# VectorE's copy of a half's PV result one row maximum later, and TensorE's next PV products one step later

## The chip, the cores and the metric

The kernel runs on 1 core of one Trainium2 chip. The metric is the device time of one execution in microseconds (us), the median of several runs. Engines: TensorE (PE; PEld is its weight load), VectorE (DVE), ScalarE (ACT), GpSimd (POOL) and SyncE (SP), which issues the DMAs.

## The reference

One transformer layer on x of shape (4, 1024, 128), bfloat16: attention with 16 heads of 64, then a mixture of experts. The change touches the attention part only.

```python
q, k, v = split_heads(x @ Wq.T + bq), split_heads(x @ Wk.T + bk), split_heads(x @ Wv.T + bv)
q, k = _apply_rope(q, k)
scores = jnp.einsum('bhqd,bhkd->bhqk', q, k) * scale        # 4 x 16 heads, 1024 x 1024 each
attn = jax.nn.softmax(scores, axis=-1)
out = jnp.einsum('bhqk,bhkd->bhqd', attn, v)
x = _layernorm(x + out.transpose(0, 2, 1, 3).reshape(B, S, 1024) @ Wo.T + bo)
x = _layernorm(x + ffn(x))     # 8 experts of 128, top 2 by sigmoid router, and a shared expert of 512
```

## The kernel before

Attention runs over 64 heads (4 batches of 16), `g` = 0 to 63, in a loop that each engine has in its own program; semaphores tie the programs together. Each engine works strictly in its written order, and a wait stops all that is behind it.

The scores of a head are made twice. Once for the row maxima: for each of 8 blocks of 128 queries, TensorE makes a pair of products of 512 columns into one of two ring buffers (`score_mm`, L370) and VectorE reduces the 128 x 1024 block to its maxima (`row_max`, L676). These run 13 blocks (`LEAD`) ahead of the head in hand. And once transposed, for the exponentials: in 16 steps `s`, TensorE makes a product of 128 keys x 512 queries (L446) into one of three PSUM slots, with the maxima already subtracted by an extra row of `q_aug`, and ScalarE takes the exponential into one of 8 buffers of `prob` (L930). Steps 0 to 7 are the first half of the queries, 8 to 15 the second. For each step there are 4 PV products (`pv_mm`, L398: 128 weights columns of `prob`, 65 columns of `vt`, the last of which gives the row sums) that add up, over the 8 steps of a half, in one PSUM bank `pO`. A half's result is copied out by VectorE (`copy_out`, L684), after both halves come the reciprocals of the sums (L688), and GpSimd multiplies (`scale`, L1002).

What sets the order around the change:

- TensorE, step `s` of head `g`: the L446 product, once ScalarE has freed its slot (it waits for the evictions up to three entries back). In even steps then `scores()`, the pair for block `8 * g + s // 2 + LEAD`, which waits until VectorE has done the maximum two blocks before. In odd steps `products()`. Then in some steps an extra product into the same three slots (`odd_product`): for the q or k of a later head in steps 0 and 2 (L378), for v in step 5 (L384), the transposition of the maxima in step 8 (L393). In even steps `products()` stands last.
- `products()` looks up two tables by `kt` = `s % 8`. `PV_AT` gives the PV products of the half in hand, `PV_LATE` those of the half before (its products 5, 6 and 7 in steps 0, 1 and 2 of the next half). Product 0 waits until VectorE has copied the half before out of `pO` (`out_copied`).
- VectorE, head `g`: 8 maxima `u` = 0 to 7. A copy waits until all 8 steps' PV products of its half are done (`pv_done`). The second half's copy of head `g - 1` stands behind maximum 0, the reciprocals behind maximum 1, the first half's copy of head `g` behind maximum 4.
- ScalarE: 16 exponentials per head, and between them the evictions of the extra products: two of q or k (L901), one of v (L896), one of the transposed maxima (L894). An exponential waits until the PV products that read its `prob` buffer 8 steps ago are done.
- GpSimd rotates the later heads' q and k and scales the results; a scaling waits for the reciprocals (`rec_done`).

Of the kernel before, what the change touches and what calls it, by code (L numbers as in the profile page):

```python
# [50 lines left out]

PV_AT = {5: (0, 1), 6: (2,), 7: (3, 4)}
PV_LATE = {0: (5,), 1: (6,), 2: (7,)}


# [57 lines left out]
def build(nc, a, out):  # L115

    ctx = ExitStack()
    with ctx:
# [248 lines left out]
        def _(pe):  # L367
# [27 lines left out]
            def pv_mm(par, h, qh, kt):  # L395

                for q in range(4):
                    mm = pe.matmul(o_view[:, q, :], prob[:, kt, q * P:q * P + P], vt[:, par, kt, h, :],  # L398
                                   start=(kt == 0 and q == 0), stop=(kt == KT - 1), skip_group_check=True)
                mm.then_inc(pv_done, 1)  # L400
# [35 lines left out]
            for g in range(NB * NH):  # L436
                par, h = g // 2 % 2, g % 2
                extra = odd_products(g)
                for s in range(16):
# [21 lines left out]
                    def products():  # L461

                        if g or qh:
                            of = g if qh else g - 1
                            for k in PV_LATE.get(kt, ()):
                                pe.wait_ge(e_done, entry(of, 8 * (1 - qh) + k) + 1)
                                pv_mm(of // 2 % 2, of % 2, 1 - qh, k)
                        for k in PV_AT.get(kt, ()):
                            if k == 0 and (g or qh):
# [172 lines left out]
        def _(dve):  # L642
# [30 lines left out]
            def row_max(r, hp, q, count):  # L673

                dve.wait_ge(score_full, count)
                dve.tensor_reduce(nmax[:, hp, q:q + 1], ring[:, r, :], AX.X, ALU.max,  # L676
                                  negate=True).then_inc(max_done, 1)

            def copy_out(g, hp, half, first):

                dve.wait_ge(pv_done, g * 16 + half * 8 + 8)
                if half == 0 and not first:
                    dve.wait_ge(scaled, g - 1)
                dve.tensor_copy(o_sum[:, hp, 4 * half:4 * half + 4, :], o_view).then_inc(out_copied, 1)  # L684

            def reciprocals(g, hp):
                dve.wait_ge(out_copied, g * 2 + 2)
                dve.reciprocal(recip[:, hp, :], o_sum[:, hp, :, DH]).then_inc(rec_done, 1)  # L688
# [4 lines left out]
            for g in range(NB * NH):  # L693
                for u in range(KT):
                    m = 8 * g + u + LEAD
                    if m < NB * NH * KT:
                        row_max(m % 2, m // KT % 2, m % KT, m + 1)
                    if u == 0 and g:
                        copy_out(g - 1, (g + 1) % 2, 1, False)
                    if u == 1 and g:  # L700
                        reciprocals(g - 1, (g + 1) % 2)
                    if u == 4:
                        copy_out(g, g % 2, 0, g < 2)
            copy_out(NB * NH - 1, 1, 1, False)
            reciprocals(NB * NH - 1, 1)
# [422 lines left out]
```

## Time and profile before

| what | value |
|---|---|
| median of 3 runs | 943.62 us (943.08 to 944.17) |
| profiled execution | 944.93 us, span from first to last instruction 943.1 us |
| busy in that span | PE 889.5 us (94%), DVE 866.8 (92%), ACT 735.0 (78%), POOL 494.4 (52%) |
| the attention heads | from about 46 us to 685 us of the span |
| granted TensorE clock, mean | 0.98 (1.00 during the heads) |

A page of the profile gives busy times by engine and by line; the waits view sums the idle time of an engine ahead of a line by what ended it; the timeline lists instructions in order of time, with neighbours of one line merged (xN), so that "4.61 ... x4" is the time from the start of the first to the end of the last. Instructions of one engine overlap a little, the next one's start lying ahead of the end of the one before. Line numbers (L684) are those of the kernel before.

### The profile page before, as it was taken

How to read it: one execution, taken by the hardware profiler on the slowest of the kernel's cores; microseconds unless marked ns; L12 is line 12 of the kernel's file. 1: busy time of each engine (PE TensorE's matmuls, PEld its weight loads, DVE VectorE, ACT ScalarE, POOL GpSimd, SP SyncE). 2: the span in 40 equal slices, each digit the busy share in tenths (PEclk: the TensorE clock that was granted, in tenths of full speed). 3: DMA queues.
4: the chain of work that ended last, by engine and by line, in shares of the span. 5: the costliest groups of instructions: out<-in, count | busy, mean ns of one | idle time of the engine just before them, and what ended most of it. 6: DMA issues, size and time to landing. Idle time of an engine off the chain costs nothing.

```text
span 943.1 us, 22737 instructions
## 1 busy us (share of the span) xinstructions
PE 889.5 (94%) x8425; PEld 563.6 (60%) x8425; DVE 866.8 (92%) x1423; ACT 735.0 (78%) x1415; POOL 494.4 (52%) x352
## 2 busy tenths in 40 slices
PE   4999999999999999999999999999988799999995
PEld 1355555555555555555555555555557669999995
DVE  6999999999999999999999999999937699999997
ACT  2599999999999999999999999999987643333330
POOL 2787767777676666776766677776052100000001
PEclk8799999999999999999999999999999899999998
DMA  6342222222222222222222222222110000000000
GB/s 168 96 107 71 57 57 48 57 46 47 49 56 57 57 49 56 47 47 46 57 53 57 52 58 47 47 47 46 24 35 2 2 1 13 12 13 12 12 12 23
DMA packets 26752, 43.46 MB, mean 46 GB/s; under 512 B 8466, under 2 KB 12562, under 8 KB 26514
## 3 DMA queue, kind: packets, MB, share of 16 engines
q1 hardware_dynamic: 26642, 42.01, 19.0%
q8 instruction: 67, 1.10, 0.5%
q14 instruction: 43, 0.35, 0.1%
HBM read 6.08 MB, written 2.10 MB: 9 GB/s over the span
## 4 chain that ended last, share of the span: by engine, by line
PE 61%; DVE 19%; ACT 9%; issue 8%; POOL 1%; DMA 1%; POOLq 0%; SPq 0%; DVEq 0%; ACTq 0%
PE pE L446 17%; PE ring L370 15%; DVE nmax L676 11%; PE pO L398 9%; ACT prob L930 8%; PE pE L604 4%; PE ring L604 4%; DVE o_sum L684 3%; PE pO L617 3%; PE pE L617 3%; PE ring L617 3%; PE pE L378 1%; POOL rstd L1072 1%; DVE xT L753 1%; DVE arena L780 1%
## 5 line engine op out<-in xcount | busy, mean ns | idle before, releaser
L676 DVE TENSOR_REDUCE nmax<-ring 128x1 bf16<-128x1024 f32 x512 | 604.7, 1214 | 6.0 <-PE ring L370 5.5
L930 ACT ACTIVATE prob<-pE 128x512 bf16<-128x512 f32 x1024 | 546.3, 613 | 32.5 <-PE pE L446 23.5
L446 PE MATMUL pE<-qk_aug 128*128 128x512 bf16 x1024 | 377.7, 382 | 9.2
L370 PE MATMUL ring<-qk_aug 128*128 128x512 bf16 x1024 | 311.3, 386 | 15.5 <-DMA qk_aug<-qk_rope 6.1
L398 PEld LDWEIGHTS pO<-vt,prob 128*128 128x128 bf16 x4096 | 215.9, 98 | 127.8 <-ACT prob L930 0.6
L398 PE MATMUL pO<-vt,prob 128*128 128x65 bf16 x4096 | 249.7, 193 | 0.4 <-ACT prob L930 0.4
L1022 POOL TENSOR_TENSOR qk_rope<-qk_cos,qk_swap 128x1024 bf16<-128x1024 bf16 x62 | 131.6, 2123 | 149.6 <-DMA qk_aug<-qk_aug 115.9
L1010 POOL TENSOR_TENSOR qk_cos<-qk_raw,cos 128x1024 bf16<-128x1024 bf16 x62 | 131.7, 2123 | 40.6 <-ACT qk_raw L901 28.7
L370 PEld LDWEIGHTS ring<-qk_aug 128*128 128x128 bf16 x1024 | 93.4, 98 | 99.2 <-DVE nmax L676 40.9
L1015 POOL TENSOR_TENSOR qk_swap<-qk_swap,sin 128x1024 bf16<-128x1024 bf16 x62 | 131.6, 2124 | 6.3 <-DMA qk_swap<-qk_raw 6.3
L446 PEld LDWEIGHTS pE<-qk_aug 128*128 128x128 bf16 x1024 | 94.8, 97 | 65.1 <-ACT prob L930 39.4
L1070 POOL TENSOR_TENSOR var<-mv,eps 128x4 f32<-128x4 f32 x16 | 3.2, 201 | 216.5 <-DVE mv L814 182.1
L901 ACT ACTIVATE qk_raw<-pE,bcol 128x512 bf16<-128x512 f32 x120 | 83.3, 694 | 3.6 <-PE pE L378 0.8
L1002 POOL TENSOR_TENSOR arena<-o_sum,recip 128x512 bf16<-128x512 f32 x64 | 66.9, 1045 | 29.6 <-DVE recip L688 29.6
L684 DVE COPY o_sum<-pO 128x260 f32<-128x260 f32 x128 | 54.8, 428 | 29.9 <-PE pO L398 23.7
L986 ACT ACTIVATE prob<-ring 128x512 f32<-128x512 f32 x48 | 28.7, 597 | 55.6 <-PE ring L604 55.6
L986 ACT ACTIVATE prob<-pE 128x512 f32<-128x512 f32 x48 | 28.7, 597 | 55.5 <-PE pE L604 55.5
L378 PE MATMUL pE<-xT,wqkv 128*128 128x512 bf16 x120 | 45.7, 381 | 0.0
L604 PE MATMUL pE<-x1T,w_hi 128*128 128x512 f32 x96 | 43.1, 449 | 0.8 <-DVE arena L780 0.4
L604 PE MATMUL ring<-x1T,w_hi 128*128 128x512 f32 x96 | 42.2, 439 | 0.4 <-DVE arena L780 0.4
L896 ACT ACTIVATE vt<-pE 128x512 bf16<-128x512 f32 x62 | 40.1, 647 | 0.0
L604 PE MATMUL pE<-x1T,w_lo 128*128 128x512 f32 x96 | 38.6, 403 | 0.0
(107 smaller groups left out, 840.8 us busy)
## 6 DMA issues: line engine op xcount, KB each, us to landing
qk_swap<-qk_raw SPq DMA_DIRECT2D x128, 128.0 KB, 2.3
qk_aug<-qk_rope SPq DMA_DIRECT2D x128, 128.0 KB, 2.3
out_dram<-arena SPq DMA_DIRECT2D x8, 256.0 KB, 2.3
raw_w<-in_w_upT SPq DMA_DIRECT2D x4, 384.0 KB, 3.6
qk_aug<-nmax_t SPq DMA_DIRECT2D x64, 2.0 KB
xtok<-in_xtok SPq DMA_DIRECT2D x1, 1024.0 KB
qk_aug<-qk_aug SPq DMA_DIRECT2D x62, 2.0 KB, 1.9
xT<-in_xT SPq DMA_DIRECT2D x1, 768.0 KB, 5.7
```

The source lines that it names most:

```text
L370: mm = pe.matmul(ring[:, r, half * 512:half * 512 + 512], q_aug[:, par, h, q * P:q * P + P], k_aug[:, par, h, half * 512:half * 512 + 512] ...
L398: mm = pe.matmul(o_view[:, q, :], prob[:, kt, q * P:q * P + P], vt[:, par, kt, h, :], start=(kt == 0 and q == 0), stop=(kt == KT - 1), ski ...
L446: pe.matmul(pE[:, at % SLOTS, :], k_aug[:, par, h, kt * P:kt * P + P], q_aug[:, par, h, qh * HALF:qh * HALF + HALF], start=True, stop=True ...
L604: mm = pe.matmul(H[c % 2][k], (w_hi, w_lo)[part][:, b, :], x1T[:, bass.ts(G, 512)], start=(part == 0), stop=(part == 1))
L617: mm = pe.matmul(o, hid[:, gp, blk, u * P:u * P + P], w3[:, blk, :], start=(part < 2 or b == 0), stop=(part < 2 or b == 3), skip_group_che ...
L676: dve.tensor_reduce(nmax[:, hp, q:q + 1], ring[:, r, :], AX.X, ALU.max, negate=True).then_inc(max_done, 1)
L684: dve.tensor_copy(o_sum[:, hp, 4 * half:4 * half + 4, :], o_view).then_inc(out_copied, 1)
L901: act.activation(qk_raw[:, k, half * 512:half * 512 + 512], pE[:, slot, :], ACT.Identity, bias=bcol[:, k:k + 1]).then_inc(e_done, 1)
L930: act.activation(prob[:, s % PBUF, :], pE[:, at % SLOTS, :], ACT.Exp, scale=SCALE).then_inc(e_done, 1)
L1010: pool.tensor_tensor(qk_cos[:, k, :], qk_raw[:, k, :], cos[:], ALU.mult).then_inc(cos_done[k], 1)
L1015: pool.tensor_tensor(qk_swap[:, k, :], qk_swap[:, k, :], sin[:], ALU.mult).then_inc(sin_done[k], 1)
L1022: pool.tensor_tensor(qk_rope[:, k, :], qk_cos[:, k, :], qk_swap[:, k, :], ALU.add).then_inc(rope_done[k], 1)
```

## The change

Two tables of places are changed. In TensorE's program the PV products 0 and 1 of a half are issued at `kt` = 6 in place of 5, in front of product 2. As `kt` = 5 is an odd step and `kt` = 6 an even one, they now stand behind that step's L446 product and its pair of score products. In VectorE's program both copies and the reciprocals stand one row maximum later: the second half's copy of the head before behind maximum 1 (it was 0), the reciprocals behind maximum 2 (1), the first half's copy behind maximum 5 (4). No instruction is added or taken away.

```diff
-PV_AT = {5: (0, 1), 6: (2,), 7: (3, 4)}
+PV_AT = {6: (0, 1, 2), 7: (3, 4)}
 PV_LATE = {0: (5,), 1: (6,), 2: (7,)}
...
                     if m < NB * NH * KT:
                         row_max(m % 2, m // KT % 2, m % KT, m + 1)
-                    if u == 0 and g:
+                    if u == 1 and g:
                         copy_out(g - 1, (g + 1) % 2, 1, False)
-                    if u == 1 and g:
+                    if u == 2 and g:
                         reciprocals(g - 1, (g + 1) % 2)
-                    if u == 4:
+                    if u == 5:
                         copy_out(g, g % 2, 0, g < 2)
```

## Rows read from the trace of the kernel before

**Rows 1.** Busy us of PE, PEld, DVE, ACT, POOL; granted clock, DMA share, GB/s.
```profile
46.00:680.00 634.00, 618.09 (x6242) 346.85 (x6238) 615.44 (x668) 603.16 (x1208) 439.39 (x298) 1.00 0.24 54
```

**Rows 2.** Waits, 100 to 700 us: us in total, times, longest us.
```profile
PEld ring L370 <- DVE nmax L676: 26.4, 63, 0.5
...
DVE o_sum L684 <- PE pO L398: 18.7, 57, 3.3
...
ACT prob L930 <- PE pE L446: 18.0, 57, 0.4
```

**Rows 3.** Chain of work that ended last, one head: start us, us, what.
```profile
409.15 0.43 DVE o_sum L684
409.58 1.14 DVE nmax L676
410.77 0.60 PE ring L370 x2
```

**Rows 4.** Timeline of VectorE, 399 to 410 us: start us, us, engine, line, operation, count.
```profile
399.02 4.61 DVE L676 TENSOR_REDUCE nmax<-ring 128x1 bf16<-128x1024 f32 x4
403.82 0.43 DVE L684 COPY o_sum<-pO 128x260 f32<-128x260 f32 x1 [0.19 <-PE pO L398]
404.16 1.22 DVE L676 TENSOR_REDUCE nmax<-ring 128x1 bf16<-128x1024 f32 x1
405.30 0.19 DVE L688 RECIPROCAL recip<-o_sum 128x8 f32<-128x8 f32 x1
405.40 3.64 DVE L676 TENSOR_REDUCE nmax<-ring 128x1 bf16<-128x1024 f32 x3
409.15 0.43 DVE L684 COPY o_sum<-pO 128x260 f32<-128x260 f32 x1
409.50 4.61 DVE L676 TENSOR_REDUCE nmax<-ring 128x1 bf16<-128x1024 f32 x4
```

**Rows 5.** The same, from 408.5 us, so that one maximum stands alone.
```profile
407.82 1.23 DVE L676 TENSOR_REDUCE nmax<-ring 128x1 bf16<-128x1024 f32 x1
```

**Rows 6.** Timeline of TensorE's matmuls, 400 to 411 us.
```profile
400.29 0.60 PE L370 MATMUL ring<-qk_aug 128*128 128x512 bf16 x2
...
401.53 0.59 PE L370 MATMUL ring<-qk_aug 128*128 128x512 bf16 x2
401.96 0.38 PE L378 MATMUL pE<-xT,wqkv 128*128 128x512 bf16 x1
...
405.05 0.41 PE L398 MATMUL pO<-vt,prob 128*128 128x65 bf16 x8
405.30 0.39 PE L384 MATMUL pE<-wqkv,xT 128*128 128x128 bf16 x4
405.73 0.39 PE L446 MATMUL pE<-qk_aug 128*128 128x512 bf16 x1
...
407.19 0.59 PE L370 MATMUL ring<-qk_aug 128*128 128x512 bf16 x2
...
408.40 0.59 PE L370 MATMUL ring<-qk_aug 128*128 128x512 bf16 x2
408.83 0.29 PE L398 MATMUL pO<-vt,prob 128*128 128x65 bf16 x4
...
410.28 0.38 PE L446 MATMUL pE<-qk_aug 128*128 128x512 bf16 x1
410.77 0.60 PE L370 MATMUL ring<-qk_aug 128*128 128x512 bf16 x2
```

**Rows 7.** Timeline of ScalarE, 399 to 405.3 us.
```profile
402.46 0.69 ACT L901 ACTIVATE qk_raw<-pE,bcol 128x512 bf16<-128x512 f32 x1
...
404.57 1.10 ACT L930 ACTIVATE prob<-pE 128x512 bf16<-128x512 f32 x2
```

**Rows 8.** Timeline of TensorE's weight loads, 399 to 412 us.
```profile
405.73 0.10 PEld L446 LDWEIGHTS pE<-qk_aug 128*128 128x128 bf16 x1 [0.21 <-ACT prob L930]
```

**Rows 9.** Timeline of GpSimd, 404 to 408 us.
```profile
407.05 1.04 POOL L1002 TENSOR_TENSOR arena<-o_sum,recip 128x512 bf16<-128x512 f32 x1
```

## The prediction

> **What bounds the kernel now.** I read five views, in this order. The busy times over the 634 us of attention heads come first [rows 1]: VectorE is busy 615.44 of 634.00 us (97%), ScalarE 603.16 (95%), TensorE's matmuls 618.09 (97%) at clock 1.00 throughout. Nothing here decides which engine is the bound; all three are nearly full, so the order in which they hand work to each other sets the time. The list of waits says who stops for whom [rows 2]: in 600 us VectorE stops before its copies for TensorE's PV products, 18.7 us over 57 times, about once per head; TensorE stops for row maxima (26.4 us, 63 times); ScalarE stops for TensorE (18.0 us, 57 times). So it goes round: VectorE waits for TensorE, TensorE for VectorE, ScalarE for TensorE. The chain of work that ended last shows the same circle once per head: copy, row maximum, scores, and so on to the next copy [rows 3]. The timelines of the engines give its durations [rows 4 to 8]. They repeat with one period: a run of four maxima begins at 399.02 and the next such run at 409.50, so a head takes **10.48 us** [rows 4].
>
> Names: in head g, E0 to E15 are the score products for the exponentials (step s), S0 to S7 the pairs of score products for the row maxima (S_u in step 2u), M0 to M7 the maxima of these, X0 to X15 the exponentials. Copy A is that of the head's first half (after M4 now), copy B that of the previous head's second half (after M0 now). In the rows M5 begins at 399.02, M0 is the last of that group of four, copy B is at 403.82, M1 at 404.16, copy A at 409.15, the next M5 at 409.50 [rows 4].
>
> The circle, link by link:
> M5 begins, S7 begins: 1.27 (409.50 to 410.77; the same from 399.02 to 400.29) [rows 4, 6].
> S7 to the next head's S0: 1.24 (400.29 to 401.53) [rows 6].
> S0 to E6: 4.20 (401.53 to 405.73) [rows 6]. ScalarE holds this stretch: the q or k product at 401.96 frees it for the eviction at 402.46, it then works without a pause through X4, which ends at 404.57 + 1.10 = 405.67, and E6 starts 0.06 later: its weight load had stood 0.21 idle for an exponential, since E6 needs X4's slot [rows 6 to 8].
> E6 to S5: 2.67 (405.73 to 408.40), TensorE without a pause [rows 6].
> S5 to the next M5: 1.10 (408.40 to 409.50): S5, the last PV product of the half at 408.83, copy A at 409.15, M5 [rows 4, 6].
> Sum 1.27 + 1.24 + 4.20 + 2.67 + 1.10 = 10.48. The whole period is explained, and only copy A lies on it. Copy B's wait of 0.19 [rows 4] is not on it: VectorE has time to make that up.
>
> **The change, part by part.** Nothing is added or taken away; the same instructions stand in another order.
>
> *Copy A behind M5.* M5 no longer waits for the last PV product. It needs only S5's result. The nearest row for that is M4, which begins 0.63 after S4 (407.19 to 407.82) [rows 5, 6], so the link S5 to M5 falls from 1.10 to 0.63: **gain 0.47**. VectorE is free by then: M4 begins 0.63 after S4, S5 comes 1.21 after S4 (407.19 to 408.40) [rows 6], and a maximum takes 1.13 before the next can start (four in 4.61, the last of them 1.22 long [rows 4, 5]).
>
> But copy A now stands ahead of M6, and S0 of the next head waits for M6 (two ring buffers: a score pair waits for the maximum two before it). M5 to copy A 1.14 (as from 404.16 to 405.30 behind M1), copy A to M6 0.35 (409.15 to 409.50), M6 to S0 1.27: together 2.76 from M5 to S0, where it was 1.27 + 1.24 = 2.51 [rows 4, 6]. **Loss 0.25.**
>
> *PV products 0 and 1 behind the scores of step 6 or 14.* Eight small products (0.25 from start to the next, 405.05 to 405.30 [rows 6]) move in each half. In the second half they move from in front of E14 to behind S7, so TensorE's own way from S7 to S0 grows from 1.24 to 1.49, and M5 to S0 by that way is 1.27 + 1.49 = 2.76, the same as by VectorE. The two losses lie side by side and count once. In the first half they move from in front of the v products (405.05) to behind S3, which follows E6. Before, they filled time in which TensorE was going to wait for X4 anyway (the v products begin at 405.30, E6 only at 405.73 [rows 6]). Behind S3 nothing covers them: E6 to S5 is the stretch without a pause. 2.67 becomes 2.92: **loss 0.25**.
>
> *Stalls that go, and what is late next.* New circle: 2.76 + 4.20 + 2.92 + 0.63 = **10.51** against 10.48, rounded at 0.01 per link. Copy B's wait goes too, and buys nothing: M2 follows copy B, but M3 waits for S3, which waits for E6 and X4 as before. VectorE's idle time moves from the copies to M3, M4 and M5.
>
> *New waits.* TensorE waits for copy A before PV product 0 of the second half. Copy A ends 1.14 + 0.43 = 1.57 after M5 begins [rows 4]; released some 0.06 later, as E6 after X4, that is 1.63. The product's turn comes 1.27 + 0.44 = 1.71 after M5 (S7 takes 0.44 as S5 does to the product behind it, 0.43 rounded up) [rows 4, 6]. So 0.08 to spare, and I take nothing; what is queued behind that wait is E15 and ScalarE's X15, so it is the tightest spot (rival 2). For the first half copy B is over long before. ScalarE needs PV product 0 before X8 may overwrite its buffer: the product starts 0.66 after E6 (E6 0.22, S3 0.44) and runs for 0.28; X8 cannot start before E8, which stands 0.22 ahead of S4 and so comes 407.19 - 0.22 - 405.73 + 0.25 = 1.49 after E6, so at least 0.55 remains [rows 6]. The reciprocals come one maximum later, and GpSimd's scaling waits for them: it starts at 407.05 [rows 9], 1.56 after the reciprocal's end (405.30 + 0.19 [rows 4]); a delay of one maximum and its neighbour's 0.10, 1.24, is covered. No DMA is issued by what moves, and SyncE's queue is passed by nothing.
>
> *The sum.* +0.03 to the head by the rounded links; their sum before rounding lies between +0.01 and +0.04, and I take 0.025. The loop has some 61 such heads (634 us and its ends, over 10.48). 61 x 0.025 = 1.5 us. The profiled execution took 944.93 (span 943.1), 1.3 above the median of 943.62; it would become 946.4, and the median **945.1**.
>
> **A floor.** Were VectorE infinitely fast, TensorE and ScalarE alone would still need S0 to E6 4.20, E6 to S7 4.55 + 0.22 (405.73 to 410.28, and E14 itself; the eight products that enter this stretch replace the eight that leave it), S7 to S0 1.49: 10.46 [rows 6]. Before, the same path was 4.20 + 4.77 + 1.24 = 10.21. So the move of the PV products takes 0.25 from what the copies could give, and the best left is 0.02 a head, 1.2 us: 942.4.
>
> **Rivals.** *1, faster: the copies' waits were the loss.* VectorE is nearly solid, and idles 0.19 before copy B and about 0.11 before copy A (405.40 + 3.64 = 409.04 to 409.15) [rows 4]. If both went, a head would be 10.18 and the kernel 61 x 0.30 = 18 us faster, 925. For it: the waits in [rows 2]. Against it: the 10.46 of the floor, which no copy enters. TensorE and ScalarE are as full as VectorE to 2% [rows 1]. In the Trainium skill, Perfetto Trace Analysis, section "Identifying the Most-Contended Engine", the engine with the highest occupancy is the one to improve first, and TensorE is to be judged by its weight loads rather than its matmul time; by that rule VectorE (97%, weight loads 346.85 of 634.00, 55%) is the engine whose gaps are worth their full price, and this rival is what the rule would give. Chance 0.07.
> *2, slower: the new wait for copy A stops TensorE* in step 14. Point of decision: the release, at 1.63 after M5, against the moment at which TensorE must have it. If that is when the product streams (1.71), it costs nothing; if TensorE must load weights after it with nothing over them, up to a 512-column product's 0.22 (half of 401.53 to 401.96 [rows 6]) follows the release: 1.85, and 0.14 is lost per head, 61 x 0.14 = 8.5 us on top of the forecast, 953.6; half of that gives 949.4. For it: the margin is the smallest in the kernel. Against it: S7 at 410.77 also starts on a late release and takes 0.60 where S5 takes 0.59 [rows 6]. Chance 0.20.
> *3, the links tie and the move of the products is hidden:* the floor's 942.4 or a little under, 941.5. Chance 0.08.
>
> **How the numbers follow.** Forecast 0.65, with a range of its own of 943 to 947; rivals 0.07, 0.20, 0.08. A measurement of this kernel tells about 0.2%, 1.9 us, from no change: 941.7 to 945.5. Two thirds of the forecast's cases (0.43) and half of rival 3 lie in it, the rest of the forecast above. Faster 0.07 + 0.04 = 0.11; same 0.43 + 0.04 = 0.47; slower 0.22 + 0.20 = 0.42. The range is 941.5 to 950.5: it leaves out rival 1 and the upper part of rival 2, some 0.12.
>
> **What would show it.** Right: the period stays within 0.05 of 10.48; no copy waits for PV products inside the loop; VectorE pauses before M3 (0.2) and M4 (0.3) for scores instead; E6's wait for X4 grows by about 0.25; S7's pause of 0.28 (410.28 + 0.22 to 410.77) nearly goes; twelve PV products in a row. Wrong: a period near 10.2 (rival 1), or TensorE stopping at the PV product behind S7 for copy A and a period near 10.6 (rival 2).

## The result, and the profile after

The changed kernel takes 942.59 us (941.91 to 944.34, 20 runs), the kernel before 943.92 us (943.08 to 945.60, 20 runs) beside it. The ratio is 0.9985 [0.9978, 0.9992]: 0.15% faster, some 1.3 us. The forecast was 945.1 with a range of 941.5 to 950.5. The time lies in the range, but on the other side of the time before, and the interval of the ratio does not contain 1.

The profiled executions differ by more, 944.93 against 942.63 us (spans 943.1 and 940.8). Of the 2.3 us between the spans, 1.3 lie in the heads: the transposition of the maxima, which TensorE does once a head, is at 50.96 and 678.36 before (627.40 apart) and for the same heads at 50.66 and 676.74 after (626.08). The other 1.0 us lies ahead of the heads and behind them, where the granted clock was lower in the profile of before: 0.74 over its first 30 us against 1.00 after, and 0.96 against 0.98 behind the heads. During the heads it was 1.00 in both.

The change is in the period of a head. VectorE after, in the view of [rows 4]:

```profile
398.99 4.61 DVE L676 TENSOR_REDUCE nmax<-ring 128x1 bf16<-128x1024 f32 x4
403.52 0.42 DVE L684 COPY o_sum<-pO 128x260 f32<-128x260 f32 x1
403.86 1.21 DVE L676 TENSOR_REDUCE nmax<-ring 128x1 bf16<-128x1024 f32 x1
404.99 0.19 DVE L688 RECIPROCAL recip<-o_sum 128x8 f32<-128x8 f32 x1
405.34 1.23 DVE L676 TENSOR_REDUCE nmax<-ring 128x1 bf16<-128x1024 f32 x1 [0.16 <-PE ring L370]
406.81 2.39 DVE L676 TENSOR_REDUCE nmax<-ring 128x1 bf16<-128x1024 f32 x2 [0.25 <-PE ring L370]
409.12 0.42 DVE L684 COPY o_sum<-pO 128x260 f32<-128x260 f32 x1
409.45 4.61 DVE L676 TENSOR_REDUCE nmax<-ring 128x1 bf16<-128x1024 f32 x4
```

The group of four now is M6, M7, M0 and M1. Its start repeats after 409.45 - 398.99 = 10.46, where it was 10.48. The transposition of the maxima repeats after 10.48 before and 10.46 after in nearly every head from the fourth to the sixtieth; some 57 heads at 0.02 are 1.1 us. Both copies (403.52, 409.12) follow the maximum ahead of them without a wait, and VectorE pauses before M3 (405.34) and M4 (406.81) for scores instead.

TensorE's matmuls and weight loads after, in the views of [rows 6] and [rows 8]:

```profile
400.28 0.59 PE L370 MATMUL ring<-qk_aug 128*128 128x512 bf16 x2
...
404.48 0.39 PE L446 MATMUL pE<-qk_aug 128*128 128x512 bf16 x1
...
405.13 0.53 PE L398 MATMUL pO<-vt,prob 128*128 128x65 bf16 x12
...
407.01 0.28 PE L398 MATMUL pO<-vt,prob 128*128 128x65 bf16 x4
407.13 0.38 PE L446 MATMUL pE<-qk_aug 128*128 128x512 bf16 x1
407.34 0.59 PE L370 MATMUL ring<-qk_aug 128*128 128x512 bf16 x2
...
409.26 0.60 PE L370 MATMUL ring<-qk_aug 128*128 128x512 bf16 x2
409.70 0.53 PE L398 MATMUL pO<-vt,prob 128*128 128x65 bf16 x12
...
410.75 0.59 PE L370 MATMUL ring<-qk_aug 128*128 128x512 bf16 x2
```

```profile
403.99 0.23 PEld L384 LDWEIGHTS pE<-wqkv,xT 128*128 128x128 bf16 x4 [0.39 <-ACT prob L930]
404.47 0.10 PEld L446 LDWEIGHTS pE<-qk_aug 128*128 128x128 bf16 x1 [0.26 <-ACT prob L930]
...
409.02 0.10 PEld L446 LDWEIGHTS pE<-qk_aug 128*128 128x128 bf16 x1 [0.38 <-ACT prob L930]
...
409.59 0.52 PEld L398 LDWEIGHTS pO<-vt,prob 128*128 128x128 bf16 x12 [0.22 <-DVE o_sum L684]
```

S0 is at 400.28, E6 at 404.48, S5 at 407.34, S7 at 409.26, the next S0 at 410.75. M5 stands alone in a narrower stretch of VectorE's timeline:

```profile
407.98 1.23 DVE L676 TENSOR_REDUCE nmax<-ring 128x1 bf16<-128x1024 f32 x1
```

So the circle of the prediction can be read off link by link:

| link | before | predicted | measured after |
|---|---|---|---|
| M5 to S0 | 2.51 | 2.76 | 410.75 - 407.98 = 2.77 |
| S0 to E6 | 4.20 | 4.20 | 404.48 - 400.28 = 4.20 |
| E6 to S5 | 2.67 | 2.92 | 407.34 - 404.48 = **2.86** |
| S5 to M5 | 1.10 | 0.63 | 407.98 - 407.34 = 0.64 |
| period | 10.48 | 10.51 | 10.47 |

One link is off, by 0.06. With it right, the circle would have come to 10.45, just under the floor of TensorE and ScalarE (10.46), and the forecast to a gain of 0.02 a head.

The waits, 100 to 700 us, in the view of [rows 2]:

```profile
PEld pE L446 <- ACT prob L930: 59.3, 174, 0.4
...
DVE nmax L676 <- PE ring L370: 22.0, 107, 0.3
PEld pE L384 <- ACT prob L930: 21.4, 56, 0.4
...
PEld pO L398 <- DVE o_sum L684: 13.1, 57, 0.8
...
DVE o_sum L684 <- PE pO L398: 11.1, 4, 3.3
...
PEld ring L370 <- DVE nmax L676: 4.3, 12, 0.5
ACT prob L930 <- PE pE L446: 1.5, 5, 0.3
```

Two lines of the kernel before are needed beside them. The first is from the view of [rows 2]. The second sums VectorE's idle time ahead of its copies (L684) between 100 and 660 us, which leaves out the end of the loop (us, times):

```profile
PEld pE L446 <- ACT prob L930: 34.8, 112, 0.4
```

```profile
  PE pO L398: 11.1, 54
```

Four waits of copies are left, all behind the loop's last maxima (687 us and later). In [rows 2] too, 7.6 of the 18.7 us (18.7 - 11.1) are three such waits at the end, so inside the heads VectorE waited 11.1 us before, 0.2 a head and all before copy B, and now waits 22.0, before the maxima. TensorE's wait for maxima (26.4 before) and ScalarE's for TensorE (18.0) have nearly gone. In their place TensorE waits longer for the exponentials: 59.3 us where it was 34.8 before the products of L446, and a new 21.4 before the v products (L384). The waits changed their place, and the head became 0.02 shorter.

### The profile page after: what moved, and what is told of

Same layout as the page of the kernel before. It is cut to its first block, busy times and chain, and to the rows that moved or that the text cites. A ratio compares the mean times of both kernels' runs of the same rounds, so it can differ in the third digit from the quotient of the medians.

```text
span 940.8 us, 22737 instructions
## 1 busy us (share of the span) xinstructions
PE 889.8 (95%) x8425; PEld 546.0 (58%) x8425; DVE 859.8 (91%) x1423; ACT 743.3 (79%) x1415; POOL 493.9 (52%) x352
## 4 chain that ended last, share of the span: by engine, by line
PE 69%; DVE 11%; ACT 10%; issue 8%; POOL 1%; DMA 1%; POOLq 0%; SPq 0%; DVEq 0%; ACTq 0%
PE pE L446 22%; PE ring L370 16%; PE pO L398 12%; ACT prob L930 9%; DVE nmax L676 5%; PE pE L604 5%; PE ring L604 4%; PE pO L617 3%; PE ring L617 3%; PE pE L617 3%; PE pE L378 1%; POOL rstd L1072 1%; DVE xT L753 1%; DVE acc L797 1%; DVE arena L780 1%
## 5 line engine op out<-in xcount | busy, mean ns | idle before, releaser
L930 ACT ACTIVATE prob<-pE 128x512 bf16<-128x512 f32 x1024 | 552.4, 609 | 23.0 <-PE pE L446 5.1
L446 PE MATMUL pE<-qk_aug 128*128 128x512 bf16 x1024 | 367.9, 382 | 12.0
L398 PEld LDWEIGHTS pO<-vt,prob 128*128 128x128 bf16 x4096 | 198.2, 98 | 105.9 <-DVE o_sum L684 14.2
L398 PE MATMUL pO<-vt,prob 128*128 128x65 bf16 x4096 | 228.7, 193 | 0.7 <-DVE o_sum L684 0.4
L446 PEld LDWEIGHTS pE<-qk_aug 128*128 128x128 bf16 x1024 | 95.2, 97 | 92.4 <-ACT prob L930 67.1
L370 PEld LDWEIGHTS ring<-qk_aug 128*128 128x128 bf16 x1024 | 88.5, 98 | 85.8 <-DVE nmax L676 16.5
L684 DVE COPY o_sum<-pO 128x260 f32<-128x260 f32 x128 | 53.5, 418 | 11.1 <-PE pO L398 11.1
L378 PE MATMUL pE<-xT,wqkv 128*128 128x512 bf16 x120 | 45.5, 379 | 0.0
L780 DVE TENSOR_TENSOR arena<-prob,pE 128x512 f32<-128x512 f32 x48 | 32.7, 680 | 6.5 <-ACT prob L986 5.0
```

The lines of the kernel that those rows point to most:

```text
L370: mm = pe.matmul(ring[:, r, half * 512:half * 512 + 512], q_aug[:, par, h, q * P:q * P + P], k_aug[:, par, h, half * 512:half * 512 + 512] ...
L446: pe.matmul(pE[:, at % SLOTS, :], k_aug[:, par, h, kt * P:kt * P + P], q_aug[:, par, h, qh * HALF:qh * HALF + HALF], start=True, stop=True ...
L930: act.activation(prob[:, s % PBUF, :], pE[:, at % SLOTS, :], ACT.Exp, scale=SCALE).then_inc(e_done, 1)
```

## The experiments

All compare with the kernel before, run beside them (medians 943.71 to 944.96 us). The theory: the period is the largest of the closed ways through the engines' orders (circles), and each move of the change lengthens or shortens certain links. The rival: what counts is VectorE's idle time, and the PV products move into time that TensorE has.

| run | copies | first half's products 0, 1 | second half's | period | time | ratio |
|---|---|---|---|---|---|---|
| change | A, B late | late | late | 10.46 | 942.59 | 0.9985 [0.9978, 0.9992] |
| e1 | old | late | old | 10.68 | 956.26 | 1.0124 [1.0108, 1.0139] |
| e2 | A, B late | old | old | 10.81 | 965.66 | 1.0223 [1.0208, 1.0238] |
| e3 | B late | old | old | 10.48 | 946.35 | 1.0019 [1.0010, 1.0029] |
| e4 | A late | old | late | 10.27 | 932.05 | 0.9865 [0.9851, 0.9880] |
| e5 | A late | late | late | 10.46 | 943.03 | 0.9992 [0.9983, 1.0002] |
| e6 | A late | old, and 2 earlier | late | 10.27 | 931.21 | 0.9870 [0.9855, 0.9884] |
| e7 | old | old | late | 10.73 | 958.37 | 1.0158 [1.0142, 1.0173] |
| e8 | A, B late | old | late | 10.27 | 932.55 | 0.9884 [0.9867, 0.9900] |
| e9 | A, B late | late | late, and 3, 4 later | 10.46 | 942.95 | 0.9990 [0.9980, 0.9999] |
| e10 | old | late | late | 10.93 | 970.87 | 1.0282 [1.0264, 1.0299] |

The period is the time from one transposition of the maxima to the next, between 300 and 345 us of each profile. The edits are against the kernel before where nothing else is said.

**e1, the disputed link alone.**

```diff
-PV_AT = {5: (0, 1), 6: (2,), 7: (3, 4)}
+PV_AT = [{6: (0, 1, 2), 7: (3, 4)}, {5: (0, 1), 6: (2,), 7: (3, 4)}]
...
-                        for k in PV_AT.get(kt, ()):
+                        for k in PV_AT[qh].get(kt, ()):
```

> Only the first half's PV products 0 and 1 move behind S3; the copies and the second half stay as before. This measures by itself the term that I had put at 0.25 a head. Circle as before, 10.48, plus what eight products cost between E6 and S5. Corrected theory (E10 had been waiting a little for X8, which hides some 0.06): E6 to S5 2.86, period 10.67, some 57 steady heads x 0.19 = 11 us, 955. As first sized (nothing hides them): 2.92, period 10.73, 958. Rival, the move is hidden: 10.48, 943.9.

Measured 956.26 us and a period of 10.68: the eight products cost 0.20 a head, not 0.25 and not nothing. TensorE in this run, E6 to S5:

```profile
401.60 0.39 PE L446 MATMUL pE<-qk_aug 128*128 128x512 bf16 x1
...
404.46 0.59 PE L370 MATMUL ring<-qk_aug 128*128 128x512 bf16 x2
```

404.46 - 401.60 = 2.86, as in the changed kernel.

**e6, why it is 0.20.** The edit of e4 (below), and the first half's table is `{5: (0, 1, 2), 7: (3, 4)}`: product 2 leaves the stretch too.

> The run with the first half's products left in place (copy A behind M5, second half's products behind S7, period 10.27), and now the first half's PV product 2 also moved out of the stretch E6 to S5, to step 5, where TensorE waits for X4 anyway. It takes 0.12 of TensorE's work out of that stretch. If TensorE alone sets the stretch: 2.66 becomes 2.54, period 10.15, 57 x 0.12 = 7 us less, 925. Theory that ScalarE's row X4, X5, v, X6, X7, X8 holds E10 there (its wait of 0.05 hid part of the moved products in the change): the stretch stays 2.66, period 10.27, 932.

Measured 931.21 us, 10.27, as e4. TensorE's E6, E10 and S5, and ScalarE's row X6 to X8 in this run:

```profile
407.90 0.39 PE L446 MATMUL pE<-qk_aug 128*128 128x512 bf16 x1
...
410.34 0.39 PE L446 MATMUL pE<-qk_aug 128*128 128x512 bf16 x1
410.56 0.59 PE L370 MATMUL ring<-qk_aug 128*128 128x512 bf16 x2
```

```profile
408.65 1.63 ACT L930 ACTIVATE prob<-pE 128x512 bf16<-128x512 f32 x3
```

X8 ends at 408.65 + 1.63 = 410.28, and E10 follows 0.06 later, the lag that E6 has behind X4 in the prediction. The same rows in the kernel before, E10 with the four products ahead of it, and X6 to X8:

```profile
408.02 0.28 PE L398 MATMUL pO<-vt,prob 128*128 128x65 bf16 x4
408.17 0.39 PE L446 MATMUL pE<-qk_aug 128*128 128x512 bf16 x1
```

```profile
406.48 1.64 ACT L930 ACTIVATE prob<-pE 128x512 bf16<-128x512 f32 x3
```

There X8 ends at 408.12 and E10 follows 0.05 later. E6 to E10 is 2.44 in both (405.73 to 408.17 before), although TensorE had 0.12 more to do in the kernel before. So ScalarE's row of exponentials and the v eviction holds E10 in both, and TensorE was waiting there for a little; the profile marks no pause at this row. Eight products more overfill that pause: in the changed kernel E6 to E10 is 2.65 (404.48 to 407.13). ScalarE's row X6 to X8 is then longer too:

```profile
405.23 1.84 ACT L930 ACTIVATE prob<-pE 128x512 bf16<-128x512 f32 x3
```

It ends at 407.07 and E10 again follows 0.06 later. That X7 and X8 now come late because E7 and E8 do is argued, and no run separates TensorE's own products from that way round through ScalarE; both start from the eight products that came in.

**e2, the copies alone.** The three lines of VectorE's program as in the change, `PV_AT` as before.

> Only the copies and the reciprocals move; the PV products stay as before. Theory of the circle: copy A now ends some 1.63 after M5 begins, and PV product 0 of the second half, still in front of E14 and S7, waits for it: S7 at about 2.10 after M5 in place of 1.27, S0 at 3.34; 3.34 + 4.20 + 2.67 + 0.63 = 10.84, 57 x 0.36 = 20 us slower, 964. Rival, VectorE's waits before the copies were the loss: about 10.18, 926.

Measured 965.66 us, 10.81. Removing VectorE's waits before the copies by moving the copies alone costs 2.2%: TensorE stops in front of E14 for the copy that now comes later.

```profile
399.61 0.42 PE L398 MATMUL pO<-vt,prob 128*128 128x65 bf16 x8 [0.45 <-DVE o_sum L684]
399.87 0.38 PE L446 MATMUL pE<-qk_aug 128*128 128x512 bf16 x1
400.08 0.59 PE L370 MATMUL ring<-qk_aug 128*128 128x512 bf16 x2
```

**e7 and e10, the products alone.** e7 is e1 with the two tables exchanged, e10 has the change's table and the old copies.

> Only the second half's PV products 0 and 1 move behind S7; copies and first half as before. S7 still waits for M5, which stands behind copy A, and S7 to S0 grows by 0.25: 1.27 + 1.49 + 4.20 + 2.67 + 1.10 = 10.73, 57 x 0.25 = 14 us slower, 958 to 959. Rival, these products fill TensorE's wait for M5 either way: 10.48, 944 to 945.

> Both halves' PV products 0 and 1 as in the change, copies and reciprocals as before. Theory of the circle: 1.27 + 1.49 + 4.20 + 2.86 + 1.10 = 10.92, 57 x 0.44 = 25 us slower, 969. That is the sum of the two halves' parts (0.20 and 0.25) measured one by one. Rival, the two parts hide one another: 958.

Measured 958.37 (10.73) and 970.87 (10.93): +0.25 for the second half's, +0.20 for the first half's (e1), and +0.45 for both. The links add. Since either part of the change alone costs 0.33 to 0.45 a head, it is no sum of two effects: the second half's products and copy A have to move together.

**e4, only the moves that belong together.**

```diff
-PV_AT = {5: (0, 1), 6: (2,), 7: (3, 4)}
+PV_AT = [{5: (0, 1), 6: (2,), 7: (3, 4)}, {6: (0, 1, 2), 7: (3, 4)}]
...
-                        for k in PV_AT.get(kt, ()):
+                        for k in PV_AT[qh].get(kt, ()):
...
-                    if u == 4:
+                    if u == 5:
                         copy_out(g, g % 2, 0, g < 2)
```

> Copy A behind M5 and the second half's PV products 0 and 1 behind S7, as in the change; the first half's products, copy B and the reciprocals stay as before. Theory of the circle: 2.76 + 4.20 + 2.67 + 0.63 = 10.26 to 10.28, floor without VectorE 4.20 + 4.52 + 1.49 = 10.21; 57 x 0.21 = 12 us faster than before, 932. Rival, in the changed kernel ScalarE's slots hold the period (E14 waits for X11 there): 10.46, 942.6.

Measured 932.05 us, 0.9865 [0.9851, 0.9880], period 10.27. TensorE in this run, S0, E6, S5, S7 and the next S0:

```profile
403.58 0.59 PE L370 MATMUL ring<-qk_aug 128*128 128x512 bf16 x2
...
407.78 0.39 PE L446 MATMUL pE<-qk_aug 128*128 128x512 bf16 x1
...
410.44 0.59 PE L370 MATMUL ring<-qk_aug 128*128 128x512 bf16 x2
...
412.36 0.60 PE L370 MATMUL ring<-qk_aug 128*128 128x512 bf16 x2
...
413.84 0.59 PE L370 MATMUL ring<-qk_aug 128*128 128x512 bf16 x2
```

S0 to E6 4.20, E6 to S5 2.66, S5 to the next S0 3.40: 10.26. By way of M5 and copy A the last link was expected at 0.63 + 2.76 = 3.39. TensorE's own way by S7 takes 1.92 + 1.48, as long, where the expectation's floor had it 0.06 shorter: E14 waits for ScalarE in this run too. The changed kernel gave this gain away by moving the first half's products as well. Of the kernels tried, e4, e6 and e8 (below) are faster than before and after alike, by 1.2 to 1.3% on before.

**e5, e8 and e3, copy B.** e5 is the change with copy B and the reciprocals at their old places, e8 is e4 with them late, e3 is the kernel before with only them late.

> The changed kernel with copy B and the reciprocals back at their old places (behind M0 and M1). Theory of the circle: copy B is on no circle in the changed kernel either, period 10.46, as changed, 942.6 to 943.6. Rival, the move of copy B brought the gain of the change: back to 10.48 or more, 945 or above.

> The change with only the first half's products left at step 5: both copies and the reciprocals later, second half's products behind S7. Now the first half's PV product 0 in step 5 waits for copy B, which ends 6.5 after M5 begins, where TensorE comes at 6.3: v products 0.2 later, E6 about 0.04 later than X4 lets it. Period 10.27 to 10.31, 932 to 934.5. Rival, the circle is wrong and the first half's products had to move with copy B: 10.46, 943.

> Only the second half's copy (copy B) and the reciprocals move; copy A and the PV products stay as before. VectorE's 0.19 before copy B goes. Theory of the circle: copy B is not on it, period 10.48, 943.9 (within 0.2%). Rival, VectorE's waits count: 10.48 - 0.19 = 10.29, 57 x 0.19 = 11 us faster, 933.

e5 943.03 (10.46), e8 932.55 (10.27), e3 946.35 (10.48): the period is the same with copy B early or late, three times. The 0.19 of VectorE's wait before copy B is worth nothing. In e8 TensorE does wait for copy B in step 5 (the weight load at 407.21 waits 0.39), and E6's own wait covers it: S0 to E6 is still 4.20 (403.50 to 407.70). e3 is nevertheless 0.19% slower, just clear of no change. It loses that in the last heads, in which no more q or k is made (the last such product, L378, is at 644.68 before; v's products go on). There the kernel before makes a head in 9.8, two of its transpositions lying at

```profile
658.77 0.22 PE L393 MATMUL pE<-ident,nmax 128*128 128x128 bf16 x1
...
668.55 0.22 PE L393 MATMUL pE<-ident,nmax 128*128 128x128 bf16 x1
```

and in e3 each takes 10.3, with a stop for copy B that nothing covers:

```profile
655.69 0.42 PE L398 MATMUL pO<-vt,prob 128*128 128x65 bf16 x8 [0.64 <-DVE o_sum L684]
...
658.05 0.22 PE L393 MATMUL pE<-ident,nmax 128*128 128x128 bf16 x1
...
668.37 0.22 PE L393 MATMUL pE<-ident,nmax 128*128 128x128 bf16 x1
```

**e9, what holds the changed kernel.** Against the changed kernel:

```diff
-PV_AT = {6: (0, 1, 2), 7: (3, 4)}
-PV_LATE = {0: (5,), 1: (6,), 2: (7,)}
+PV_AT = [{6: (0, 1, 2), 7: (3, 4)}, {6: (0, 1, 2)}]
+PV_LATE = [{0: (5,), 1: (6,), 2: (7,)}, {0: (3, 4, 5), 1: (6,), 2: (7,)}]
...
-                            for k in PV_LATE.get(kt, ()):
+                            for k in PV_LATE[1 - qh].get(kt, ()):
...
-                        for k in PV_AT.get(kt, ()):
+                        for k in PV_AT[qh].get(kt, ()):
```

> The changed kernel with the second half's PV products 3 and 4 moved from step 15 to step 0 of the next head, behind S0 and the q or k product. TensorE's way from S7 to S0 falls from 1.49 to 1.24, and the floor of TensorE and ScalarE from 10.46 to 10.21. If the changed kernel is held by that floor alone: 10.21 to 10.28, 929 to 932. If the circle through copy A and M6 (2.78 + 4.20 + 2.86 + 0.63 = 10.47) holds it as much: 10.46, as changed, 942.6 to 943.6.

Measured 942.95 us, 10.46, not faster than the changed kernel. TensorE's own way is 0.25 shorter, and it now stops before S0 for M6:

```profile
399.42 0.11 PEld L370 LDWEIGHTS ring<-qk_aug 128*128 128x128 bf16 x2 [0.56 <-DVE nmax L676]
...
409.88 0.11 PEld L370 LDWEIGHTS ring<-qk_aug 128*128 128x128 bf16 x2 [0.55 <-DVE nmax L676]
```

So the circle through copy A and M6 holds the period at 10.46 by itself. That the other circle, TensorE and ScalarE alone, is as long in the changed kernel is worked out from its rows (4.20 + 4.78 from E6 to S7 + 1.49 = 10.47); no run has taken VectorE's circle away to show it.

## Why the prediction missed, point by point

- *The kernel is bound by a circle, not by an engine.* Right. Ten runs moved one or more links, and each period came out within 0.04 of the sum of the links that was expected before the run, which from e1 on has the failed term below put right.
- *Copy A behind M5, gain 0.47.* Right: S5 to M5 took 0.64 where 0.63 was predicted.
- *Copy A ahead of M6 and products behind S7, one loss of 0.25 for both.* Right: M5 to S0 is 2.77 (2.76 predicted), and e9 shows that making the one way shorter leaves the other.
- *The first half's products, "Behind S3 nothing covers them: E6 to S5 is the stretch without a pause ... loss 0.25".* **This step failed.** The stretch had a hidden wait: E10 stood for X8, at the end of ScalarE's row. That covers some 0.05 of the 0.25; the loss is 0.19 to 0.20 (2.86 in the changed kernel, 10.68 in e1). It could have been seen in the timeline of before: the link of 2.67 is longer than the work in it, since E10 followed its four PV products 0.15 behind their start where such a group takes 0.12. On a sum whose terms nearly cancel (+0.50 - 0.47), 0.05 turned +0.03 into -0.02.
- *Copy B's wait buys nothing.* Right for the 57 heads (e3, e5, e8). That it can cost something in the last heads I had not considered.
- *The new wait for copy A (rival 2) costs nothing.* Right. The weight load does wait, 0.22 in the row at 409.59, but the products start 409.70 - 409.26 = 0.44 behind S7, as forecast.
- *VectorE's idle time moves to M3 and M4.* Right: 0.16 and 0.25 marked (0.2 and 0.3 forecast). E6's wait for X4 did not grow by 0.25; the v products took most of that over (0.39 for X3, at 403.99), as they now come early. E14's wait for ScalarE (0.38, at 409.02) was not forecast.
- *The floor, 10.46.* It came out (10.47), partly by luck. The prediction let the eight products that enter between E6 and S7 cancel the eight that leave. They do, but at 0.19 and 0.18, not 0.25 each: S5 to S7 falls only from 2.10 (408.40 to 410.28, and 0.22 for E14) to 1.92 (407.34 to 409.26), with E14's wait in it.
- *Rivals.* Rival 1 (925) fell: e2 gives VectorE its copies without waits and is 2.2% slower, and e3 takes the wait before copy B away by itself and keeps the period of 10.48. The rule of the Trainium skill (Perfetto Trace Analysis, "Identifying the Most-Contended Engine") named there, to optimize the engine with the highest occupancy first, did not lead to the time: VectorE is the fullest by it (97%), and its wait before copy B was worth nothing. Rival 3 gave nearly the measured number (942.4 for 942.59) and its reason in part: the two ways do tie, but of the products' 0.25 only 0.05 was hidden.

## What to carry to other kernels

Where several engines are within a few per cent of full, write down one period as a closed chain of links and check that it sums to the period; a wait is worth what its link is worth on that chain. Here the marked 0.19 before copy B was worth nothing; copy A's place, with an unmarked pause of 0.11 and the copy's own 0.35, was worth 0.46 on the link from S5 to M5, and 0.25 of that came back on the next link. Before calling a stretch pure work of one engine, sum its instructions at their bare spacing: what is left over is a hidden wait for another engine, and it pays for part of what is moved in. And when a change is made of several moves, price each alone: here one of them (the first half's products) took back 0.19 to 0.20 us a head, and leaving it out (e4) turns 0.15% into 1.3%.

## What was not expected of the hardware

A weight load that starts late because of a wait cost next to nothing here, while 512-column products were still running: in the changed kernel the load of the first of twelve PV products waits 0.22 for copy A (57 such waits, 13.1 us in all), and the distance from S7 to these products is 0.44 (409.26 to 409.70) against 0.43 in the first half (404.70 to 405.13, behind S3), where no wait is marked. In e2, where the wait for the copy outlasted the products ahead of it, the PV products themselves stopped for 0.45. The twelve take 0.37 to the next product with the wait (409.70 to 410.07) and without it (405.13 to 405.50), as three groups of four at 0.12.
